# A GRU graph kernel on one core: z * h on GpSimd beside the tanh, two VectorE operations behind it, and a new order of work on all engines

## The diff under test

The new state is formed as z * h - (z - 1) * c. The update gate z goes to an SBUF buffer z_s instead of back to PSUM, GpSimd forms zh = z * h (it needs z, not the tanh), and VectorE forms (z - 1) * c in one operation and subtracts it from zh in a second. In the order of the queues many steps move; on VectorE the residual agg_lo of the next group's aggregation is now behind the new state, where it stood ahead of it. Many of the slot constants change, nearly all of them for the head and the tail. The moved loops that are not shown are moved whole, without a change in them.

```diff
 PRE_OFF = 9
 PRE_DEG = 10
-PRE_SQ = 0
+PRE_SQ = -1
 PRE_NORM_MAX = 0
 PRE_NORM = 2
 PRE_ART_SERIES = 7
-PRE_ART_LN = 8
-PRE_ART_END = 9
+PRE_ART_LN = 9
+PRE_ART_END = 10
 PRE_XT = 10
 PRE_MM = 11
 PRE_SUPSQ = 12
@@ -65,7 +65,7 @@
 PRE_X1 = 16
 PRE_X1_HI = 17
 PRE_X1_LO = 17
-PRE_X1T = 17
+PRE_X1T = 16
 PRE_PAIR = 17
 DEG_MOVE = 8
 ADJ_MOVE = 8
@@ -109,9 +109,9 @@
 HEAD_DEG = 10
 HEAD_SQ = 0
 HEAD_NORM_MAX = 0
-HEAD_NORM = 1
+HEAD_NORM = 5
 HEAD_ART_SERIES = 5
-HEAD_ART_LN = 9
+HEAD_ART_LN = 7
 HEAD_ART_END = 6
 HEAD_XT = 9
 HEAD_MM = 10
@@ -123,32 +123,32 @@
 HEAD_V = 13
 HEAD_V_BN = 14
 HEAD_LN = 14
-HEAD_LN_POW = 15
+HEAD_LN_POW = 16
 HEAD_X1 = 16
 HEAD_X1_HI = 17
-HEAD_X1_LO = 17
-HEAD_X1T = 18
-HEAD_PAIR = 14
-HEAD_DINV = 11
+HEAD_X1_LO = 18
+HEAD_X1T = 20
+HEAD_PAIR = 17
+HEAD_DINV = 13
 TAIL_V2 = -2
 TAIL_V2_BN = -2
 TAIL_LN2 = -1
-TAIL_LN2_POW = 0
-TAIL_X2 = 2
-TAIL_Z = 3
-TAIL_Y = 4
-TAIL_Y_BN = 4
-TAIL_LN3 = 4
+TAIL_LN2_POW = 2
+TAIL_X2 = 1
+TAIL_Z = 2
+TAIL_Y = 2
+TAIL_Y_BN = 2
+TAIL_LN3 = 2
 TAIL_LN3_POW = 5
-TAIL_X3 = 7
-TAIL_X3T = 8
-TAIL_REL = 9
-TAIL_CONV = 10
-TAIL_V4 = 12
-TAIL_V4_BN = 12
-TAIL_LN4 = 13
-TAIL_LN4_POW = 14
-TAIL_OUT = 14
+TAIL_X3 = 9
+TAIL_X3T = 10
+TAIL_REL = 11
+TAIL_CONV = 12
+TAIL_V4 = 15
+TAIL_V4_BN = 15
+TAIL_LN4 = 16
+TAIL_LN4_POW = 20
+TAIL_OUT = 17
 
 WARM = 4
 
@@ -242,7 +242,8 @@
...
-        d_s = sb("d_s", [P, 2, W])
+        z_s = sb("z_s", [P, 2, W])
+        zh_s = sb("zh_s", [P, 2, W])
...
@@ -491,36 +492,16 @@
             def slot(b, t):
                 for m, u in earlier(b, t, 1):
                     h_old = h_first if u < G else h_st
-                    ge(pool, cand_ready, S * m + u + 1)
+                    ge(pool, z_ready, S * m + u + 1)
+                    ge(pool, h_done, S * m + u + 1 - G)
                     if u < G:
                         ge(pool, h_first_ready, G * m + u + 1)
-                    pool.tensor_tensor(d_s[:, u % 2], h_old[:, u % G], c_s[:, u % 2], ALU.subtract).then_inc(d_ready, 1)
+                    pool.tensor_tensor(zh_s[:, u % 2], h_old[:, u % G], z_s[:, u % 2], ALU.mult).then_inc(zh_ready, 1)
...
@@ -635,27 +637,21 @@
                 for p, g in pre(b, t, PRE_X1_HI, HEAD_X1_HI):
                     ge(act, x1_ready, G * p + g + 1)
                     act.activation(n_first[:, g, 0], x1_pre[:, g], ACT.Copy).then_inc(n_first_hi, 1)
-                for m, u in following(b, t):
-                    ge(act, agg_ps, S * m + u + 1)
-                    act.activation(agg_hi[:, u % 2], p_agg[:, :], ACT.Copy).then_inc(agg_hi_ready, 1)
+                for p, g in pre(b, t, PRE_X1, HEAD_X1):
+                    ge(act, ln1_ready, G * p + g + 1)
+                    ge(act, x1_post_in[g], 16 * p)
+                    apply(x1_pre, v1, ln1, g, x1_ready)
                 for p in pre_batch(b, t, PRE_ART_LN, HEAD_ART_LN):
                     ge(act, art_step, ART_STEPS * p + 7)
                     act.activation(art[:, 11], art[:, 7], ACT.Ln).then_inc(art_ln_done, 1)
                     if p == 0:
                         act.activation(act_junk[:, 0, 0:1], half16[:, 0, 0:1], ACT.Tanh)
+                for m, u in following(b, t):
+                    ge(act, agg_ps, S * m + u + 1)
+                    act.activation(agg_hi[:, u % 2], p_agg[:, :], ACT.Copy).then_inc(agg_hi_ready, 1)
...
                 if live(b):
                     ge(act, zg_ps, S * b + t + 1)
-                    act.activation(p_zg[t % 2][:, :], p_zg[t % 2][:, :], ACT.Sigmoid, bias=bias_rz[:, 1:2],
+                    ge(act, h_done, S * b + t - 1)
+                    act.activation(z_s[:, t % 2], p_zg[t % 2][:, :], ACT.Sigmoid, bias=bias_rz[:, 1:2],
                                    scale=down[:, 1:2]).then_inc(z_ready, 1)
...
+                if live(b):
+                    ge(dve, hn_ps, n + 1)
+                    ge(dve, r_ready, n + 1)
+                    dve.scalar_tensor_tensor(out=p_n[t % 2][:, :], in0=p_n[t % 2][:, :], scalar=bias_hn[:, 0:1],
+                                             in1=r_s[:, t % 2], op0=ALU.add, op1=ALU.mult).then_inc(t_done, 1)
+                for m, u in earlier(b, t, 1):
+                    ge(dve, z_ready, S * m + u + 1)
+                    ge(dve, cand_ready, S * m + u + 1)
+                    dve.scalar_tensor_tensor(out=p_zg[u % 2][:, :], in0=z_s[:, u % 2], scalar=1.0, in1=c_s[:, u % 2],
+                                             op0=ALU.subtract, op1=ALU.mult).then_inc(qc_done, 1)
+                    ge(dve, qc_done, S * m + u + 1)
+                    ge(dve, zh_ready, S * m + u + 1)
+                    if u < G:
+                        ge(dve, hT_ps, G * (m - 1) + u + 1)
+                    dve.tensor_tensor(h_st[:, u % G], zh_s[:, u % 2], p_zg[u % 2][:, :], ALU.subtract).then_inc(h_done, 1)
+                for q, g in post(b, t, POST_OUT, TAIL_OUT):
+                    ge(dve, ln4_ready, G * q + g + 1)
+                    for c in range(C):
+                        last = dve.tensor_scalar(v4[:, g, c], v4[:, g, c], mv4[:, C * g + c, 0:1],
+                                                 col(ln4[:, RSTD], g, c), ALU.subtract, ALU.mult)
+                    last.then_inc(out_ready, 1)
+                for m, u in following(b, t):
+                    ge(dve, agg_hi_ready, S * m + u + 1)
+                    dve.tensor_tensor(agg_lo[:, u % 2], p_agg[:, :], agg_hi[:, u % 2], ALU.subtract)\
+                        .then_inc(agg_lo_ready, 1)
...
-                if live(b):
-                    ge(dve, hn_ps, n + 1)
-                    ge(dve, r_ready, n + 1)
-                    dve.scalar_tensor_tensor(out=p_n[t % 2][:, :], in0=p_n[t % 2][:, :], scalar=bias_hn[:, 0:1],
-                                             in1=r_s[:, t % 2], op0=ALU.add, op1=ALU.mult).then_inc(t_done, 1)
-                for m, u in following(b, t):
-                    ge(dve, agg_hi_ready, S * m + u + 1)
-                    dve.tensor_tensor(agg_lo[:, u % 2], p_agg[:, :], agg_hi[:, u % 2], ALU.subtract)\
-                        .then_inc(agg_lo_ready, 1)
-
-                for m, u in earlier(b, t, 1):
-                    ge(dve, z_ready, S * m + u + 1)
-                    ge(dve, d_ready, S * m + u + 1)
-                    dve.tensor_tensor(p_zg[u % 2][:, :], p_zg[u % 2][:, :], d_s[:, u % 2], ALU.mult).then_inc(zd_done, 1)
-                    ge(dve, zd_done, S * m + u + 1)
-                    if u < G:
-                        ge(dve, hT_ps, G * (m - 1) + u + 1)
-                    dve.tensor_tensor(h_st[:, u % G], p_zg[u % 2][:, :], c_s[:, u % 2], ALU.add).then_inc(h_done, 1)
```

More of the change, by code:

```diff
@@ L448, in slot @@
                                            n_first[:, g].rearrange("p s c d -> p (s c d)")).then_inc(first_turned[g], 16)
+                if ADJ_MOVE <= t < ADJ_MOVE + G and live(b):
+                    g = t - ADJ_MOVE
+                    read, there = G * (b - 1) + g + 1, G * b + g + 1
+                    ge(sp, conv_ps, read)
+                    ge(sp, adjT_ready, there)
+                    sp.dma_start(adjT_post[:, g], adjT_pre[:, g]).then_inc(adjT_post_in[g], 16)
+                if t >= S - G - 1 and t < S - 1 and live(b + 2):
+                    g = t - (S - G - 1)
+                    at, read = (b + 2) * BG + C * g, G * (b + 1) + g + 1
+                    ge(sp, v1_done, read)
+                    load_x(at, g)
+                for q, g in post(b, t, POST_OUT + 1, TAIL_OUT + 1):
+                    at, rows = q * BG + C * g, G * q + g + 1
+                    ge(sp, out_ready, rows)
+                    dst = out[bass.ds(at, C), :, :].rearrange("c n d -> n c d")
+                    sp.dma_start(dst, v4[:, g]).then_inc(out_stored[g], 16)
+                for m, u in earlier(b, t, 1):
+                    if u < SN:
+                        split = SN * m + u + 1
+                        ge(sp, hl_ready, split)
+                        sp.dma_start_transpose(n_st[:, u % G].rearrange("p s c d -> p (s c) d"),
+                                               hs_st[:, u % G].rearrange("p s w -> p (s w)")).then_inc(n_turned[u % G], 16)
                 if t >= S - G:
@@ L454, in slot @@
                         load_adj(at, g)
[L455 to L470, removed]
             run(slot)
@@ L547, in slot @@
                         .then_inc(x_tan_ready, 1)
+                for p, g in pre(b, t, PRE_NORM, HEAD_NORM):
+                    part = slice(C * g, C * g + C)
+                    ge(pool, art_max, G * p + g + 1)
+                    pool.tensor_tensor(art[:, 1, part], art[:, 0, part], half16[:, 0, part], ALU.pow).then_inc(art_norm, 1)
+                for q, g in post(b, t, POST_LN4_POW, TAIL_LN4_POW):
+                    part = slice(C * g, C * g + C)
+                    ge(pool, mv4_ready, G * q + g + 1)
+                    pool.tensor_tensor(ln4[:, VAR_EPS, part], mv4[:, part, 1], consts16[:, EPS_4_C, part], ALU.add).then_inc(ln4_part, 1)
+                    ge(pool, ln4_part, G * q + g + 1)
```

(144 more changed lines are left out.)

148 lines of the change are left out of this document (43 added, 105 removed).

## What the kernel has to compute

```python
A = (adj != 0).astype(x.dtype)
h = x
for l in range(weight.shape[0]):            # 5
    m = jnp.einsum('bnd,de->bne', h, weight[l])
    agg = jnp.einsum('bij,bid->bjd', A, m)
    h = _gru_cell(agg, h, w_ih, w_hh, b_ih, b_hh)

def _gru_cell(m, h, ...):
    ...
    r = jax.nn.sigmoid(i_r + h_r)
    z = jax.nn.sigmoid(i_z + h_z)
    n = jnp.tanh(i_n + r * h_n)
    return (1.0 - z) * n + z * h
```

## Where the time went without the edit

| | |
|---|---|
| time, median of 3 runs | 1056.47 us (1055.92 to 1056.53) |
| the profiled execution: time, span | 1056.29 us, 1054.5 us |
| TensorE (PE) busy in the span | 966.0 us (92%) |
| VectorE (DVE) busy | 858.9 us (81%) |
| ScalarE (ACT) busy | 877.5 us (83%) |
| GpSimd (POOL) busy | 787.5 us (75%) |
| mean granted clock of TensorE | 0.99 |
| TensorE busy from 0 to 100 us | 68.6 us |
| TensorE busy from 100 to 980 us | 839.4 us |
| TensorE busy from 980 to 1054 us | 58.1 us |

### Its profile

The page is one execution under the profiler, slowest core; times in us unless marked ns, Lnnn a source line. Parts: engine busy times, 40 slices in busy tenths (PEclk is TensorE's granted clock), DMA queues, the critical chain, the costliest instruction groups (busy, mean ns, idle before and its releaser), DMA issues.

```text
span 1054.5 us, 20910 instructions
## 1 busy us (share of the span) xinstructions
PE 966.0 (92%) x6308; PEld 603.1 (57%) x6308; DVE 858.9 (81%) x2742; ACT 877.5 (83%) x1994; POOL 787.5 (75%) x1070
## 2 busy tenths in 40 slices
PE   5498989999999989999899999999899998999976
PEld 3344645675566645576456755666455764666455
DVE  4657698888987988978988889879889789878675
ACT  7687889878998789888898789987897888886653
POOL 4755888778795897958887787958979588865453
PEclk9699999999999999999999999999999999999999
DMA  5244362324523444324523245243444243233301
GB/s 122 42 109 105 79 129 51 81 61 110 121 41 91 91 100 94 88 51 97 134 52 81 66 107 120 41 91 91 101 96 85 51 102 61 41 81 91 80 1 41
DMA packets 233535, 86.45 MB, mean 82 GB/s; under 512 B 173904, under 2 KB 225232, under 8 KB 233424
## 3 DMA queue, kind: packets, MB, share of 16 engines
q1 hardware_dynamic: 231968, 84.38, 35.9%
q10 hardware_dynamic: 1456, 0.72, 0.3%
HBM read 17.90 MB, written 8.39 MB: 25 GB/s over the span
## 4 chain that ended last, share of the span: by engine, by line
PE 40%; POOL 21%; DVE 20%; issue 9%; ACT 8%; DMA 2%; DVEq 0%; POOLq 0%; SPq 0%; ACTq 0%
POOL hs_st L579 5%; POOL d_s L497 5%; PE p_b L1076 3%; PE p_agg L1040 3%; DVE res L903 3%; DVE h_st L847 3%; DVE p_z L843 3%; PE p_b L1077 3%; PE p_a L1099 3%; POOL deg_pre L585 3%; PE p_n L1022 3%; DVE st L780 3%; PE p_r L1023 2%; PE p_r L1026 2%; PE p_r L1022 2%
## 5 line engine op out<-in xcount | busy, mean ns | idle before, releaser
L579 POOL TENSOR_TENSOR hs_st<-h_st,hs_st 128x512 f16<-128x512 f32 x128 | 149.6, 1168 | 163.0 <-ACT hs_st L686 163.0
L833 DVE SCALAR_TENSOR_TENSOR p_n<-p_n,bias_hn,r_s 128x512 f32<-128x512 f32 x160 | 120.9, 756 | 119.4 <-ACT r_s L633 119.3
L497 POOL TENSOR_TENSOR d_s<-h_st,c_s 128x512 f32<-128x512 f32 x128 | 162.8, 1272 | 31.0 <-ACT c_s L706 31.0
L633 ACT ACTIVATE r_s<-p_r,bias_rz,down 128x512 f32<-128x512 f32 x160 | 124.9, 781 | 6.4 <-PE p_r L1026 6.2
L681 ACT ACTIVATE p_z<-p_z,bias_rz,down 128x512 f32<-128x512 f32 x160 | 119.8, 749 | 11.1 <-PE p_z L1026 9.8
L706 ACT ACTIVATE c_s<-p_n,bi,down 128x512 f32<-128x512 f32 x160 | 123.9, 774 | 0.3 <-PE p_n L1026 0.3
L686 ACT ACTIVATE hs_st<-h_st 128x512 f16<-128x512 f32 x128 | 80.2, 626 | 48.8 <-DVE h_st L847 48.6
L843 DVE TENSOR_TENSOR p_z<-p_z,d_s 128x512 f32<-128x512 f32 x160 | 110.6, 691 | 6.0 <-POOL d_s L497 4.8
L847 DVE TENSOR_TENSOR h_st<-p_z,c_s 128x512 f32<-128x512 f32 x160 | 110.6, 692 | 5.5
L837 DVE TENSOR_TENSOR agg_lo<-p_agg,agg_hi 128x512 f16<-128x512 f32 x160 | 109.3, 683 | 4.0 <-ACT agg_hi L640 1.9
L640 ACT ACTIVATE agg_hi<-p_agg 128x512 f16<-128x512 f32 x160 | 96.4, 602 | 17.2 <-PE p_agg L1040 17.1
(11 more groups left out here) (209 smaller groups left out, 2906.5 us busy)
## 6 DMA issues: line engine op xcount, KB each, us to landing
x_in<-in_x_dram SPq DMA_DIRECT2D x32, 256.0 KB, 3.4
adj_in<-in_adj_dram SPq DMA_DIRECT2D x32, 256.0 KB, 3.0
x_post<-x_pre SPq DMA_DIRECT2D x32, 256.0 KB, 2.7
adjT_post<-adjT_pre SPq DMA_DIRECT2D x32, 256.0 KB, 2.5
out_dram<-v SPq DMA_DIRECT2D x32, 256.0 KB, 2.5
n_st<-hs_st SPq DMA_TRANSPOSE x128, 3.1
hs_first<-n_first SPq DMA_TRANSPOSE x32, 3.6
res<-in_L_gnn_weight_dram ACTq DMA_DIRECT2D x1, 320.0 KB, 5.5
```

Of the source, the lines that this page charges most:

```text
L497: pool.tensor_tensor(d_s[:, u % 2], h_old[:, u % G], c_s[:, u % 2], ALU.subtract).then_inc(d_ready, 1)
L579: pool.tensor_tensor(hs_st[:, u % G, 1], h_st[:, u % G], hs_st[:, u % G, 0], ALU.subtract)\
L633: act.activation(r_s[:, t % 2], p_r[:, :], ACT.Sigmoid, bias=bias_rz[:, 0:1], scale=down[:, 0:1])\
L833: dve.scalar_tensor_tensor(out=p_n[t % 2][:, :], in0=p_n[t % 2][:, :], scalar=bias_hn[:, 0:1], in1=r_s[:, t % 2], op0=ALU.add, op1=ALU.mul ...
```

## Timing with the edit

New time over old: 1.0453, so slower.

| | before | after |
|---|---|---|
| time, median of 5 runs | 1056.53 us (1055.92 to 1056.68) | 1104.55 us (1098.89 to 1108.55) |
| ratio | | 1.0453 (95%: 1.044 to 1.0466) |
| profiled execution: time, span | 1056.29 us, 1054.5 us | 1098.89 us, 1096.9 us |
| busy: TensorE, VectorE | 966.0 us, 858.9 us | 982.1 us, 921.8 us |
| busy: ScalarE, GpSimd | 877.5 us, 787.5 us | 883.4 us, 823.1 us |

The change made the kernel slower by 48 us. The profiled execution is the quickest of the five and shows 42 us of them. The number of instructions on VectorE (2742) and GpSimd (1070) is the same in both, but VectorE is busy for 62.9 us longer and GpSimd for 35.6 us longer. TensorE too is busy for 16.1 us longer with the same 6308 matmuls, at a mean granted clock of 0.979 instead of 0.99.

The account below looks back on a forecast made before the run. TensorE was taken to bound the steady run, with at most about 41 us to win; 1056 - 12 (waits) + 1 (longer VectorE operation) gave about 1045 us, range 1024 to 1062 us.

Parts of the forecast that it names:

- The price of the new operation: VectorE's first new-state operation, 0.69 us, becomes a kind taking 0.76 us: 160 times 0.07, about 11 us more busy time.
- Only 1 us lost to a busier VectorE, since it was busy for 81% of the span: On VectorE, the longer first operation of the new state was to cost 1 us of kernel time.
- A third of two waits, 12 us, won by taking GpSimd from behind the tanh: TensorE's steady-run waits for gating (27.3 us) and third-layer residual (9.3 us), 36.6 us together, were to shrink by 12 us.
- It adds nothing to TensorE: The change was to give TensorE, busy 839.4 of 880 us in the steady run, no added work.
- The case for slower: agg_lo 1.4 us later on VectorE stalls TensorE 0.2 us in 160 slots: 1088 us, or 1060 us; chance of slower 0.20.
- Head and tail, a few us either way: Work moved in the run's head and tail was to bring nothing sure, a few us either way.

## Afterwards

### Why the prediction was wrong

The main cause: the new VectorE operation (z - 1) * c reads both of its tensors from SBUF, and while GpSimd is in an operation on 512 columns such an operation stands still. With the tanh written to PSUM instead, everything else of the change kept but the wait that guards that buffer, the kernel takes 1054.8 us instead of 1104.6 us (before: 1056.5 us). The converse, the old kernel with its add moved to two SBUF tensors, is 11.8 us slower.

- **The price of the new operation: this step failed.** It was priced by its kind, 0.76 us as for the other operation of two tensors and a scalar, 0.07 us more than the old one, 11 us of busy time in all, 1 us of it in the kernel's time. The kind costs nothing: its median is 0.692 us against 0.690 us. What matters is where the tensors lie. The 65 that began inside a 512-column operation of GpSimd took 0.73 to 1.67 us, and the mean of all 160 was 0.857 us, 26.5 us more in all. Other operations fell into GpSimd's time too: the scaled support plus x_in went from 344 to 498 ns, the ends of the artanh from 159 to 554 ns and from 176 to 938 ns. Together that is 65 us of VectorE.
- **Only 1 us lost to a busier VectorE, since it was busy for 81% of the span: failed.** TensorE waited for VectorE in single slots, as the profile before showed (27.3 us in the steady run for r times h_n, the gating). That wait grew to 45.6 us. Over the whole span it is 32.5 us in the kernel before, 46.5 us in the changed kernel and 18.6 us once the new operation is no longer stretched (the tanh in PSUM).
- **A third of two waits, 12 us, won by taking GpSimd from behind the tanh: not seen in the time.** These are TensorE's waits for the gating and for the third layer's residual. VectorE's idle time behind GpSimd, 4.8 us, did go, but the time came back inside the operation that no longer waited. Where nothing stretches it, with the tanh in PSUM, the wait for the gating does fall, over the whole span from 32.5 to 18.6 us. Against that the wait for the residual rises from 10.1 to 14.8 us, one of 2.4 us for agg_lo appears and TensorE is busy for 9.5 us longer, so the kernel wins 1.7 us. In the old order, with the tanh in PSUM, the sum even costs 4.8 us (1061.1 us): the wait for the gating is 36.1 us there. By the trace the adjacency's comparison on VectorE is stretched in that kernel, from 447 to 779 ns.
- **"It adds nothing to TensorE": right for the work, not for the time.** The number of matmuls is the same, but TensorE was busy for 982.1 us instead of 966.0 us. By estimate, 966.0 us at a granted clock of 0.99 would be 977 us at 0.979, so the lower clock accounts for about 11 of the 16 us. In their profiled executions the four kernels with the new order have 975.5 to 989.2 us at 0.972 to 0.979, the four with the old order 966.0 to 970.2 us at 0.987 to 0.99. So it comes with the order and not with the sum. The wait for the residual goes the same way: 14.8 to 15.0 us in the new order, 10.1 us in the old. What in the order lowers the clock isn't shown.
- **The case for slower: its mechanism was wrong.** It was agg_lo behind the new state, 1088 us. The wait appeared, 7.8 us in 19 places, but with agg_lo ahead of the new state again the kernel takes 1102.1 us.
- **Head and tail, a few us either way: right.** The stretch from the first gating to the last grew by 42.6 us, the span by 42.4 us.

Sum and order don't add up to the loss. The sum alone costs 21.4 us, the new order with the old sum 32.4 us, both 48.0 us; with the tanh in PSUM the new order is 6.2 us quicker than the old one (1054.8 against 1061.1 us). An order decides which operations of VectorE fall in GpSimd's time. For the new order with the old sum the trace shows the support's operation at 551 ns, 26.7 us more in all. It also shows TensorE busy for 10.1 us longer and its waits for the gating and the residual 17.3 and 4.7 us longer, 32.1 us together. That the support's operation is behind the wait for the gating is read from the trace, not shown by a run. Nor was it tried which of the moved loops does it.

### What to carry to other kernels

Where VectorE and GpSimd both are busy, look at each VectorE operation for how many of its tensors lie in SBUF: one of them in PSUM, where it is produced anyway, kept the operation at 0.69 us and was worth 49.7 us here. When you price an operation, look at its slowest instances and not only at its kind or its median, and look for small operations that end together with one of the other engine. After such a change in one place, expect operations in other places to stretch or relax, since the two engines now meet at other times. And when only the order of work changed, compare TensorE's busy time and granted clock too: here the new order cost 9.5 us of TensorE even where the collisions of the new operation were gone.

### What was not expected of the hardware

- A VectorE operation on 16 columns of SBUF, 0.16 to 0.18 us alone, took up to 1.20 us beside GpSimd: it loses nearly all that is left of GpSimd's operation, however small it is itself. GpSimd's operation on four columns took 0.65 us instead of 0.20 us behind VectorE's.
- GpSimd's powers on 4 or 16 columns, about 1.0 us each, stretch nothing: 64 of the new operations started beside one, and none took more than 0.70 us. Beside GpSimd's operations on 512 columns, as long or a little longer, all 65 were stretched. The kernels here don't show why.
- A group of four VectorE operations on 128 columns that together take 1.14 us when undisturbed took 2.06 us where GpSimd's 1.16 us operation started between two of them:

```profile
523.34 2.06 DVE L875 SCALAR_TENSOR_TENSOR v<-v,ball,x_in 128x128 f32<-128x128 f32 x4
...
523.57 1.16 POOL L581 TENSOR_TENSOR hs_st<-h_st,hs_st 128x512 f16<-128x512 f32 x1
```

- With one tensor in PSUM and one in SBUF, fp32, the two-tensor operation on 512 columns takes 0.685 us, with both in SBUF 0.692 us at the median: PSUM costs nothing there.
